# A depthwise 7x7 layer on TensorE: fp32 taps replaced by high and low fp16 parts in opposite partition halves

**Profile.** The page is one execution under the profiler, slowest core; times in us unless marked ns, Lnnn a source line. Parts: engine busy times, 40 slices in busy tenths (PEclk is TensorE's granted clock), DMA queues, the critical chain, the costliest instruction groups (busy, mean ns, idle before and its releaser), DMA issues.

```text
span 3843.8 us, 176626 instructions
## 1 busy us (share of the span) xinstructions
PE 3568.8 (93%) x64768; PEld 2913.2 (76%) x64768; DVE 2737.2 (71%) x6624; ACT 2106.6 (55%) x3972; POOL 893.4 (23%) x969
## 2 busy tenths in 40 slices
PE   5999999999999999999999999999999999999999
PEld 3677777778777777777778777787777787777786
DVE  5677777777767777677777677777777777767862
ACT  2565555556555556555565554565565565555562
POOL 1122222222222222222222222222222222222221
PEclk9999999999999999999999999999999999999999
DMA  5566666666666666666666666666666666666653
GB/s 128 102 159 145 149 150 148 153 150 153 148 151 151 157 151 148 150 156 151 156 154 151 150 153 150 145 155 152 147 155 154 147 151 152 152 148 159 150 124 79
DMA packets 1407163, 565.17 MB, mean 147 GB/s; under 512 B 1307202, under 2 KB 1381411, under 8 KB 1406371
## 3 DMA queue, kind: packets, MB, share of 16 engines
q1 hardware_dynamic: 1369506, 453.07, 53.6%
q0 software_dynamic: 36864, 100.71, 9.1%
HBM read 305.13 MB, written 248.41 MB: 144 GB/s over the span
## 4 chain that ended last, share of the span: by engine, by line
PE 53%; SPq 27%; DMA 9%; issue 9%; DVE 2%; DVEq 0%; POOL 0%; POOLq 0%
PE ps_l L793 51%; SPq L296 13%; SPq L307 8%; DMA out_dram<-X 8%; SPq L317 1%; SPq L360 1%; PE ps_l L814 1%; DVE X L715 1%; DMA BT<-bias_scratch 1%; DVE BN L646 1%; SPq L320 1%; PE ps_sum L786 1%; SPq L331 1%; SPq L327 1%; SPq L271 0%
## 5 line engine op out<-in xcount | busy, mean ns | idle before, releaser
L793 PE MATMUL ps_l<-N,HK 64*64 64x252 f32 (+3 forms) x43008 | 3425.6, 374 | 0.1
L793 PEld LDWEIGHTS ps_l<-N,HK 64*64 64x64 f32 x43008 | 2334.7, 134 | 327.0 <-issue 4.8
L793 PE MATMUL ps_l<-U,MY 64*64 64x252 f32 (+1 forms) x18432 | 2226.1, 390 | 209.5 <-issue 199.8
L483 ACT ACTIVATE N<-X,COEF 128x256 f32 (+2 forms) x3840 | 2077.5, 591 | 97.7 <-PE ps_l L793 26.8
L793 PEld LDWEIGHTS ps_l<-U,MY 64*64 64x64 f32 x18432 | 1328.6, 139 | 451.5 <-issue 268.0
L444 POOL DMA_DIRECT2D out_dram<-X x768 | 524.5, 689 | 2551.1 <-DVE X L725 2511.4
L646 DVE BATCH_NORM_STATS2 BN<-X 128x6 f32 (+1 forms) x3072 | 1038.8, 411 | 32.7 <-DMA X<-in_x_dram 13.7
L715 DVE SCALAR_TENSOR_TENSOR X<-ps_l,X 64x512 f32 (+3 forms) x1152 | 793.7, 689 | 355.5 <-PE ps_l L793 323.7
L725 DVE SCALAR_TENSOR_TENSOR X<-ps_l,C,X 128x512 f32 (+1 forms) x768 | 571.3, 744 | 567.9 <-PE ps_l L793 552.9
L490 ACT ACTIVATE COEF<-MOM 128x8 f32<-128x8 f32 x128 | 26.7, 208 | 1585.9 <-DVE MOM L683 1585.9
L814 PE MATMUL ps_l<-ONES,BT 64*64 64x256 f16 x3072 | 434.0, 274 | 23.4 <-DMA BT<-bias_scratch 20.6
(11 more groups left out here) (67 smaller groups left out, 157.8 us busy)
## 6 DMA issues: line engine op xcount, KB each, us to landing
X<-in_x_dram SPq DMA_DIRECT2D x1536, 128.0 KB, 3.4
out_dram<-X SPq DMA_DIRECT2D x768, 128.0 KB, 4.0
out_dram<-X POOLq DMA_DIRECT2D x768, 128.0 KB, 3.9
HK<-hankel_scratch SPq DMA_DIRECT2D x192, 469.0 KB, 6.9
hankel_scratch<-STAGE SPq DMA_DIRECT2D x32, 1407.0 KB
HM<-shift_scratch SPq DMA_DIRECT2D x192, 48.0 KB, 3.3
BT<-bias_scratch SPq DMA_DIRECT2D x192, 1.0 KB
C<-l_coef_scratch SPq DMA_DIRECT2D x96, 2.0 KB, 3.6
```

The lines of the kernel that those rows point to most:

```text
L483: act.activation(dst, src[:, :, i, :], IDENT, scale=COEF[kind][rows, h, i:i + 1], bias=COEF[kind][rows, h, NI + i:NI + i + 1]).then_inc(do ...
L793: ins = pe.matmul(ps[OWN[o], images, x0:x1], w, v[:, images, x0 + dx:x1 + dx], start=first, stop=last)
```

**Starting point.**

- median of 3 runs: 3832.13 us (3824.53 to 3846.92)
- profiled execution, its span: 3845.6 us, 3843.8 us
- PE busy, weight loads (PEld): 3568.8 us (93%), 2913.2 us (76%)
- DVE busy: 2737.2 us (71%)
- ACT busy: 2106.6 us (55%)
- POOL busy: 893.4 us (23%)
- granted TensorE clock, mean: 0.97
- DMA: 147 GB/s

**Reference program.**

```python
# x: 32 x 384 x 64 x 64 float32
# layer 0: group norm over 12 channels, a shift of whole pixels per group of 8 channels, a depthwise 3x3 kernel
x = x + _L0_conv_ref(_gn(x), L0_conv_offset)
# layer 1: group norm, then five depthwise branches (7x7, 5x3, 3x5, 1x7 then 7x1, 1x5 then 5x1) and a bias
out = dwconv(x, w77, 3, 3) + dwconv(x, w53, 2, 1) + dwconv(x, w35, 1, 2) + dwconv(dwconv(x, w7w, 0, 3), w7h, 3, 0) + dwconv(dwconv(x, w5w, 0, 2), w5h, 2, 0) + bias
x = x + out
```

**Patch.** The second layer's fp32 product is replaced by three fp16 products. The kernel table is split into a high fp16 part KH and a low rest (14 matrices a channel in place of 7, half as wide). The normalised rows N1 (one buffer in place of three) are split too: ScalarE writes the high part in fp16 (five instructions), GpSimd subtracts it for the low part (four instructions). HL holds, for each group of images, the high part in one partition half and the low part in the other. A 128x64 tile multiplies both with the high table in one matmul over all columns; the low table times the high part runs in 64x64 tiles on half of the columns. The bias product is a 128x64 tile as well. U0 has two buffers in place of three. The first layer's arithmetic is the same, but its order beside the second layer's is new, as is the order of VectorE's and ScalarE's work.

```diff
-        U0 = sb("U0", [P, 3, BLK], f32)
-        N1 = sb("N1", [P, 3, BLK], f32)
-        HK = sb("HK", [P, GC, ROW], f32)
+        U0 = sb("U0", [P, 2, BLK], f32)
+        N1 = sb("N1", [P, BLK], f32)
+        H1 = sb("H1", [P, BLK // 2], f16)
+        HL = sb("HL", [P, 3, 2, BLK], f16)
+        HK = sb("HK", [P, GC, ROW], f16)
...
+        def part(rows, s):
+            return rows.rearrange("p (c s m) -> p c s m", c=BC, s=2)[:, :, s, :]
...
+            def low_l1(g, k):
+                n = g * PERIOD + k
+                pool.wait_ge(u0_ready, nth(n + LAG if live(g, k + LAG - 1) else NBLOCKS))
+                for r in range(2):
+                    if r > 0:
+                        pool.wait_ge(l1_ready, nth(n * L1_OPS + r))
+                    pool.wait_ge(h1_ready, nth(n * H1_OPS + r + 1))
+                    pool.tensor_tensor(part(HL[OWN[1 - r], k % 3, r, :], 0), part(N1[OWN[r], :], 0),
+                                       part(HL[OWN[r], k % 3, r, :], 0), ALU.subtract).then_inc(l1_ready, 1)
+                pool.wait_ge(h1_ready, nth(n * H1_OPS + 3))
+                for r in range(2):
+                    pool.wait_ge(l1_ready, nth(n * L1_OPS + r + 2))
+                    pool.tensor_tensor(part(HL[OWN[r], k % 3, r, :], 1), part(N1[OWN[r], :], 1),
+                                       H1[OWN[r], :].rearrange("p (c m) -> p c m", c=BC), ALU.subtract)\
+                        .then_inc(l1_ready, 1)
...
                 for k in ks:
+                    if live(g, k - LAG + 1):
+                        low_l1(g, k - LAG + 1)
                     if live(g, k - LAG - 1):
                         store(g, k - LAG - 1)
                     if live(g, k + 1):
...
+                if live(g, k - 1):
+                    act.wait_ge(h1_ready, nth((g * PERIOD + k) * H1_OPS))
+                    act.wait_ge(l1_ready, nth((g * PERIOD + k) * L1_OPS))
+                for i in range(NI):
+                    scaled(g, k, 1, i, n1_images[:, :, i, :], ALL, n1_ready)
+                act.wait_ge(n1_ready, nth((g * PERIOD + k + 1) * NI))
                 if live(g, k - 3):
                     act.wait_ge(conv_done, nth((g * PERIOD + k - 2) * BC))
-                for i in range(NI // 2):
-                    scaled(g, k, 1, i, n1_images[:, k % 3, :, i, :], ALL, n1_ready)
-                for i in range(NI // 2, NI):
-                    for r in range(2):
-                        scaled(g, k, 1, i, n1_images[OWN[1 - r], k % 3, :, i, :], OWN[r], n1_ready)
+                for r in range(2):
+                    act.activation(part(HL[OWN[r], k % 3, r, :], 0), part(N1[OWN[r], :], 0), IDENT).then_inc(h1_ready, 1)
+                act.activation(H1[:, :].rearrange("p (c m) -> p c m", c=BC), part(N1[:, :], 1), IDENT).then_inc(h1_ready, 1)
+                for r in range(2):
+                    act.activation(part(HL[OWN[1 - r], k % 3, r, :], 1), part(N1[OWN[r], :], 1), IDENT)\
+                        .then_inc(h1_ready, 1)
...
+            def both_parts(k, c, t):
                 ps = ps_l1[(k + c) % 3][:, :].rearrange("p (i x) -> p i x", i=NI)
+                for o in range(2):
+                    if t == 0:
+                        pe.matmul(ps[OWN[o], :, :], BT[:, k % NQ, c, :], ONES[:, :].rearrange("p (i x) -> p i x", x=W),
+                                  start=True, stop=False)
+                    else:
+                        n = t - 1
+                        x0, x1 = max(0, R - n), min(W, W + R - n)
+                        pe.matmul(ps[OWN[o], :, x0:x1], rows_l1(k, c, ALL, n),
+                                  images_l1(k, c, ALL, o)[:, :, x0 + n - R:x1 + n - R], start=False, stop=False)
+
+            def low_rows(k, c, r, n):
+                ps = ps_l1[(k + c) % 3][:, :].rearrange("p (i x) -> p i x", i=NI)
                 x0, x1 = max(0, R - n), min(W, W + R - n)
+                for o in (r, 1 - r):
+                    images = slice(0, NI // 2) if o == r else slice(NI // 2, NI)
+                    ins = pe.matmul(ps[OWN[o], images, x0:x1], rows_l1(k, c, OWN[r], K + n),
+                                    images_l1(k, c, OWN[r], o)[:, images, x0 + n - R:x1 + n - R],
+                                    start=False, stop=r == 1 and n == K - 1)
+                return ins
...
             def steps(g, ks):
                 for k in ks:
+                    for c in range(BC):
+                        for t in range(K0):
+                            first_layer(g, k, c, t)
+                        second_layer(g, k - LAG, c)
+                        if c == 2 and live(g, k - 1) and (k - 1) % NQ == NQ - 1:
                             sums(g, k - 1, 1)
+                        if c == 3 and live(g, k + 4) and (k + 4) % NQ == NQ - 1:
                             sums(g, k + 4, 0)
+                        for t in range(K):
+                            second_layer_low(g, k - LAG, c, t)
```

More of the change, by code:

```diff
@@ L74, in conv_block_kernel @@
     R = K // 2
-    TAPS = K
+    TAPS = 2 * K
     K0 = 3
@@ L92, in conv_block_kernel @@
     out_v = out.rearrange("(h i r) (g q c) y x -> g q c h r y i x", h=NH, r=2, q=NQ, c=BC)
-    table_d = nc.dram_tensor("table_scratch", (C * ROW + P,), f32, kind="Internal").ap()
-    hankel_d = nc.dram_tensor("hankel_scratch", (GC, H, ROW), f32, kind="Internal").ap()
+    table_d = nc.dram_tensor("table_scratch", (C * ROW + P,), f16, kind="Internal").ap()
+    hankel_d = nc.dram_tensor("hankel_scratch", (GC, H, ROW), f16, kind="Internal").ap()
     shift_d = nc.dram_tensor("shift_scratch", (NBQ, TAPS0, 2 * H), f32, kind="Internal").ap()
@@ L115, in conv_block_kernel @@
         N0 = sb("N0", [P, W + BC * NI * N0STR + W], f32)
-        U0 = sb("U0", [P, 3, BLK], f32)
-        N1 = sb("N1", [P, 3, BLK], f32)
-        HK = sb("HK", [P, GC, ROW], f32)
-        STAGE = sb("STAGE", [P, ROW + H], f32)
+        U0 = sb("U0", [P, 2, BLK], f32)
[3 more added lines that the diff above has]
+        HK = sb("HK", [P, GC, ROW], f16)
+        STAGE = sb("STAGE", [P, ROW + H], f16)
         MY = sb("MY", [P, NQ, TAPS0, H], f32)
@@ L125, in conv_block_kernel @@
         PAR = sb("PAR", [P, P], f32)
-        ONES = sb("ONES", [P, NP // 2], f16)
+        ONES = sb("ONES", [P, NP], f16)
         BT = sb("BT", [P, NQ, BC, H], f16)
@@ L147, in conv_block_kernel @@
         KT = sb("KT", [CP, CT, K * K], f32)
+        KH = sb("KH", [CP, CT, K * K], f16)
         KM = sb("KM", [CP, CT, 1], f32)
@@ L211, in conv_block_kernel @@
         n1_ready = sem("n1_ready")
+        h1_ready = sem("h1_ready")
+        l1_ready = sem("l1_ready")
         upper_l0_done = sem("upper_l0_done")
@@ L217, in conv_block_kernel @@
         CHAIN = 6
-        JOBS0 = K0
-        JOBS1 = 1 + K
-        PASSES = 4
         X1_OPS = 3
         SPACING = 10
-        LATE = 1 + PASSES * (K + 2)
-        N1_OPS = NI // 2 + NI
+        H1_OPS, L1_OPS = 5, 4
         ALL = slice(0, P)
@@ L329, in load_l1_coef @@
                                      ap=[[0, P], [1, BC * 4]])).then_inc(l1_coef_loaded[q], 16)
-                for r in range(2):
-                    sp.dma_start(BT[r * H:r * H + 2, q, :, :],
-                                 bass.AP(tensor=bias_d.tensor, offset=address((g * NQ + q) * BC * 2 * H),
-                                         ap=[[H, 2], [2 * H, BC], [1, H]])).then_inc(l1_coef_loaded[q], 16)
+                sp.dma_start(BT[0:2, q, :, :],
+                             bass.AP(tensor=bias_d.tensor, offset=address((g * NQ + q) * BC * 2 * H),
+                                     ap=[[H, 2], [2 * H, BC], [1, H]])).then_inc(l1_coef_loaded[q], 16)
             apart = STAGE[0:(GC - 1) * SPACING + 1:SPACING, :]
@@ L452, in displace @@
                 pool.wait_ge(n0_ready, nth((g * PERIOD + k + 1) * NI))
-                if live(g, k - 3):
-                    pool.wait_ge(l0_done, nth(2 * (g * PERIOD + k - 2)))
-                pool.tensor_copy(U0[:, k % 3, :].rearrange("p (n x) -> p n x", x=W), frame(at)).then_inc(u0_ready, 1)
+                if live(g, k - 2):
+                    pool.wait_ge(l0_done, nth(2 * (g * PERIOD + k - 1)))
+                if live(g, k - LAG):
+                    pool.wait_ge(l1_ready, nth((g * PERIOD + k - LAG + 1) * L1_OPS))
+                pool.tensor_copy(U0[:, k % 2, :].rearrange("p (n x) -> p n x", x=W), frame(at)).then_inc(u0_ready, 1)
+            def low_l1(g, k):
[13 more added lines that the diff above has]
+                        .then_inc(l1_ready, 1)
             def steps(g, ks):
@@ L522, in steps @@
                         normalise_l1(g, k - LAG + 1)
+                    if live(g, k + 3) and (k + 3) % NQ == NQ - 1:
+                        root(g, k + 3, 0)
+                    if live(g, k + 1):
+                        normalise_l0(g, k + 1)
                     if live(g, k - 1) and (k - 1) % NQ == NQ - 1:
                         root(g, k - 1, 1)
[L525 to L528, removed]
             s3 = slots(act, 0)
@@ L631, in l1_tables @@
```

(145 more changed lines are left out.)

7 lines of the change are left out of this document (3 added, 4 removed).

**After the run.** Change in run time: +13.5%.

The changed kernel takes 4352.16 us (median of 4 runs, 4350.31 to 4353.48) against 3833.51 us in the same session: 1.1349 times as long, 95% interval 1.1315 to 1.1383. I had forecast 3600 us.

What follows compares the result with a forecast made beforehand. TensorE was taken as the bound: a block of 19.96 us loses about 2.2 us net, about 1.3 us returns through tile-shape changes, and 18.7 us was expected. Over 192 blocks the forecast was 3600 us, 3330 to 3880.

Steps and rivals of the forecast that it cites:

- TensorE's share: TensorE's time for a block: 19.96 us before the change, forecast at 18.7 us after it.
- the 3.2 us of bias, clock and waits: Rest of the old TensorE block beyond 5.0 us of first-layer and 11.8 us of second-layer records.
- 11.8 to 9.2 us: Second-layer product on TensorE a block: 11.8 us in fp32 become 9.2 us in fp16, the bias growth included.
- the bias product's 0.4 us: Growth of the bias product on TensorE, about 0.4 us a block.
- The eight changes of tile shape: On TensorE, draining records cost 0.16 us at each change, 1.3 us a block together, perhaps more with weight loads.
- TensorE bounds the kernel where the change acts: Starting claim: TensorE is busy 93% of the span, VectorE 71%, ScalarE 55%, GpSimd 23%.
- ScalarE at most 18.0: ScalarE's 16 normalisations of 0.587 us plus five new conversions come to at most 18.0 us a block.
- The rival: Mixed-type GpSimd subtractions take 4 us, the tied chain 22.4 us a block, the kernel about 4300 us; slower 0.24.
- GpSimd's subtraction: One subtraction reads as many elements as the 1,897 ns copy; four take 7.6 us, GpSimd about 12.3 us a block.
- The tied chain of normalisation, conversion and subtractions: One buffer of normalised rows ties ScalarE and GpSimd: 4.7 + 1.7 + 7.6 = 14.0 us a block.
- ScalarE's conversions: Five new conversions a block on ScalarE, of four times the elements, at most 1,721 ns each.

**Why the prediction was wrong.**

The main cause of the slowdown: TensorE's products became cheaper, but it now stands idle for 891 us, 774.9 us of them for one tile, the displaced rows that GpSimd copies, and it runs at half clock behind these waits. The rows come late twice in each unit of three blocks, because the coefficients of a new unit come too late. One wait goes with the first layer's coefficients, whose last small operation, the shift, stands behind 8.5 us of other VectorE work. With only that operation moved to right behind its variance the kernel took 3994.66 us in place of 4352.16, and 63 of the 125 waits were left. The other goes with the second layer's coefficients: ScalarE and GpSimd stand for them in the order of their queues, with the first layer's next block behind. With only the first layer's normalisation and copy put ahead there the kernel took 4120.08 us, and 57 waits were left.

GpSimd's subtractions lengthen both: with only these four a block cut to an eighth (and the rest of the low part left at zero) the kernel took 3798.81 us. With the early shift and the short subtractions it took 3768.89 us, and the wait for the displaced rows was 88.7 us. These are lengthenings of the same chains, not sums to add. Why even that kernel stays above the forecast of 3600 us is open.

- **TensorE's share was forecast as a gain, and it is one, larger than forecast.** I put a block at 18.7 us; a fed block takes 15.9 us. The prediction kept the 3.2 us of bias, clock and waits of the old block as if they were work. (Its sum also has a slip: 11.8 to 9.2 us is 2.6 us less, not 2.2, since the bias product's 0.4 us was taken off twice; the 18.7 goes by 2.6.) The eight changes of tile shape were put at 1.3 us a block. Streaming alone comes to 6 x 0.21 + 0.21 + 7 x 0.21 + 7 x 0.105 = 3.7 us a channel by the old record spacing, an estimate, and a channel took 3.98, so about 0.3 us a channel and 1.2 us a block: near it. Most of the 0.3 us stands where the shape changes: the first layer's records took 1.39 us up to the bias product in place of 1.26, the high taps 1.58 us up to the low ones in place of 1.47. The Trainium skill (TensorEngine Tiling (Array Packing), Key Properties) says that a change of tiling mode drains the engine; the trace fits that, at about 0.12 us a change, though no run here tells a drain from the weight loads behind it.
- **The step that failed is "TensorE bounds the kernel where the change acts".** It was read from busy shares of the old kernel (93, 71, 55, 23%) and carried over to the new one by adding up each engine's work a block. The forecast had no other engine above TensorE's 18.7 us a block (ScalarE at most 18.0), and the measured busy time of each of them stayed within TensorE's 15.9 us (VectorE 3048.8 / 192 = 15.9 us, of which some 2 us are small operations that were held up). What decided is a chain that runs once in three blocks: evacuation (the result added to X), variance, root, shift, normalisation, copy, first matmul. It takes 22.8 us where TensorE has 15.9 us of work meanwhile. The prediction held one chain against the block, that of the normalised rows, but not this one. The full difference of the kernels shows it, in lines on ScalarE's and VectorE's order that the cut ahead of the prediction leaves out:

```diff
+                        root(g, k + 3, 0)
...
-                        root(g, k + 4, 0)
...
+                        variances(g, k + 3, 0)
...
+                        shifts(g, k + 3, 0)
...
-                        variances(g, k + 4, 0)
...
-                        shifts(g, k + 4, 0)
```

The old kernel computed these coefficients one step before their first use; the new one computes and uses them in the same step. I spoke of the new order in describing the change, but took no duration for it. That the earlier step would have kept the old slack is argued; no run put it back.

- **The rival named the right engine by the wrong way.** I gave GpSimd's subtraction 1.9 us and named 4 us as the way to a slower kernel. It took 2.13 us. The Trainium skill (GPSIMD Engine Reference, Elementwise — side-by-side cycle accounting) gives 4,497 ns for 2,048 elements, half of which, 2.25 us, would be an estimate for this one; the trace is near it. The tied chain of normalisation, conversion and subtractions, forecast at 14.0 us, measured 14.7 us where it ran back to back, in the kernel with both orders mended (the shift moved, and the first layer put ahead). What I had not counted is that a subtraction stops VectorE's small operations: one on 48 elements a row took 928 ns on average in place of 225, another on 8 elements 945 ns, against 714 in the old kernel, where the copy of the displaced rows already held it. With each subtraction replaced by two writes of zeros of nearly the same length, the two ran in 225 and 180 ns, and the kernel took 4021.34 us in place of 4352.16.
- **ScalarE's conversions were bounded at 1.72 us and took 1.06 us.** That erred to the safe side and decided nothing.
- **Half clock was left out.** A long wait is paid twice: behind a wait of 6.91 us the granted clock was 0.50, and 24 records took 3.04 us in place of 1.45; behind one of 4.93 us they took 3.02. The mean clock fell from 0.97 to 0.89.
- **My own theory fell short as well.** I expected about 3250 us with both orders mended, and it took 4000.05 us although the wait for the displaced rows was down to 12.0 us. The next limits, a single buffer of normalised rows, a bias table that loads late and square roots behind normalisations in ScalarE's queue, lie just under the first one. Which of them is worth how much stays open, and no run put back the three buffers of normalised rows. The displaced rows' two buffers in place of three cost next to nothing in the changed kernel: GpSimd's copy waited for TensorE once, 12.9 us.

**What to carry to other kernels.**

When a change makes the bounding engine faster by a fifth, list every chain between the other engines that runs once in several blocks and hold its length against the new, shorter block: here a chain of 22.8 us that the old block had covered became the limit. In a diff that reorders an in-order queue, look for a tiny operation that others wait for and add up what stands in front of it. A wait removed shows the next one, and even gains that end different waits need not add: the two changes of order each ended one of the two waits for the displaced rows, and together they took 4000.05 us where the better one alone took 3994.66.

**What the runs showed of the hardware.**

GpSimd's two-input operation held up VectorE operations that take two inputs from SBUF: with subtractions running the square on 48 elements a row averaged 928 ns (2,204 ns at most), with zeros written 225 ns (247 ns at most). A copy with one input did so too: in the kernel before, a product on 8 elements took 1.80 us while the 1.90 us copy ran, and 714 ns on average. An operation that read PSUM and SBUF was untouched (167 ns in the changed kernel, 167 ns in the kernel before), and so were the statistics on SBUF with one input (410 and 411 ns). The Trainium skill (SBUF — State Buffer, SBUF: two separate sides) says that VectorE and GpSimd share a port pair that one holds for a whole instruction, with two SBUF inputs against a GpSimd operation that reads; the trace agrees for the squares and products. A one-input operation on 8 elements, the maximum and the added constant, stood as well: 1,008 ns on average with subtractions, 317 ns with zeros, where the longest still took 994 ns, about as long as one write of zeros (945 ns).
